# A macaron block on one core: the gated product kept in PSUM for its two halves, and a reordered ScalarE queue

## The chip, the core and the metric

The kernel runs on one core of a Trainium2 chip. The metric is device time in microseconds (us) of one execution, as the median over runs. TensorE is called PE here, VectorE DVE, ScalarE ACT, GpSimd POOL, and SyncE (which only issues DMAs) SP.

## The reference

Input x has 8 sequences of 256 tokens, 256 features each. A half-weighted gated MLP, an attention block and a second half-weighted gated MLP (same weights) follow one another. The MLP weights arrive as 4-bit codes with a scale per block of 32.

```python
def ffn(x):                       # MLP_DIM = 2048, weights dequantised from 4-bit codes * scales
    gate, up = x @ Wg.T, x @ Wu.T
    gelu = jnp.tanh(0.7978845608 * (gate + 0.044715 * gate**3)) * gate * 0.5 + gate * 0.5
    return (gelu * up) @ Wd.T
def attn(x):                      # 16 heads of 16, causal, ALiBi bias, fp32
    q, k, v = split(x @ Wqkv.T + b_qkv)
    p = softmax(where(causal, q @ k.T / 4 + bias, -1e9))
    return (p @ v) @ Wout.T + b_out
x = x + 0.5 * ffn(layernorm(x))
x = x + attn(layernorm(x))
x = x + 0.5 * ffn(layernorm(x))
```

## The kernel before

The 2048 tokens are cut into four token tiles of 512. The first MLP is f = 0 to 3, the second f = 4 to 7, a token tile each. An MLP tile has 16 hidden blocks n of 128 (N = 16 f + n). Per block PE does `gate` (6 matmuls into PSUM bank GATE), `up` (6 into bank UP) and, one block later, `down` (12 matmuls into the two ACC banks). Accuracy comes from splitting operands into a high and a low half: weights and normalised x as two f16 parts, the hidden product as two f32r parts. So each hidden block needs four steps off PE: `gelu` on ACT (L448, bank GATE to buffer T), `inter` on DVE (L669, T = UP * scale * T), `inter_high` on ACT (L452, ih = T rounded) and `inter_low` on DVE (L674, il = T - ih). il and T lie at the same address. For f > 0 there is one GATE and one UP bank: `gate` of the next block waits for `gelu_done`, `up` (L885) for `inter_done`, and `down` for both halves.

During f = 0 the weights are dequantised on the way (DVE `dequant`, ACT `w_high`, POOL `w_low`), with the SP queue loading codes and scales. A common power-of-two scale of the gate and up weights is found first (`scale_bounds`, `scale_factors` on DVE, from `sca`, two loads that ACT issues) and taken back in `gelu` and `inter` through `w_down`.

The order of all work is written out by hand: five instruction streams loop over half tiles c = -4 to 11 (`STEPS`), and in each over four steps u, two hidden blocks per step. With the MLP tiles f = 2 to 5 runs the attention of batch c = 0 to 7: 16 heads in 8 pairs, two pairs per step. A pair passes twice through the two SCORE banks: `scores` (PE L969) followed by `maxima` (DVE L709 to L713, mask and row maximum), and later, transposed with the maximum subtracted, `scores_t` (PE L1005 to L1010) followed by `exps` (ACT L491, Pf), `p_high` (ACT L498, Ph = f16 of Pf), `p_low` (POOL L398, Pl) and `values` (PE L1028). As both use the SCORE banks, each of them waits for the reader of the one before. `context_sums` and `context_scaled` (DVE) normalise into `cx`, which `transpose_ctx` (PE) reads once per batch. ACT swaps its function table twice per step (GELU at L448, exponential at L538), 1.28 us each.

ACT's part of a step, in program order (extras of single steps left out):

```python
gelu(N); inter_high(N); gelu(N + 1); act.activation(warm[:], ..., ACT.Exp)
inter_high(N + 1)
exps(c, 2 * u);     p_high(c, 2 * u)
exps(c, 2 * u + 1); p_high(c, 2 * u + 1)
```

PE's part: `gate(n0)`, `scores`, `up(n0)`, [`v_project`, `transpose_ctx` or `qk_project`], `down`, `scores`, `gate(n0+1)`, [`transpose_att`], `up(n0+1)`, `values`, `scores_t(2u)`, `down`, [`qk_project`, `transpose_max` or `out_project`], `scores_t(2u+1)`. At the last step of an MLP tile the two halves of the next normalised x are transposed through GATE and UP (`transpose_y`).

Of the kernel before, what the change touches and what calls it, by code (L numbers as in the profile page):

```python
# [17 lines left out]
ALU = mybir.AluOpType  # L18
# [30 lines left out]
def macaron_kernel(nc, x, gate_pk, gate_sc, up_pk, up_sc, down_pk, down_sc, wqkv, bqk, bv, wout, bout, aux, out):  # L49
    ctx = ExitStack()  # L50
    with ctx:
# [47 lines left out]
        ring = (cursor[0] + 31) // 32 * 32  # L99
        T, cursor[0] = place("T", [P, 2, TILE], F32, ring)  # L100
        il, _ = place("il", [P, 2, TILE], F32R, ring)
# [6 lines left out]
        Tx, e = place("Tx", [P, 2, TILE], F32, cursor[0] - 2 * 2 * 384 * 4 + 2048)  # L108
        ilx, _ = place("ilx", [P, 2, TILE], F32R, e - 2 * TILE * 4)
        ihx, _ = place("ihx", [P, 2, TILE], F32R, e)  # L110
# [3 lines left out]
        cx = sb("cx", [P, 2, D], F32)  # L114
# [29 lines left out]
        sc_top = sem("sc_top")  # L144
        x_first = [sem(f"x_first{h}") for h in range(2)]
# [138 lines left out]
        def _(sp):  # L284
            xv = x.rearrange("b (s p) d -> p (b s) d", p=P)
            ov = out.rearrange("b (s p) d -> p (b s) d", p=P)
            for r in range(len(ROUNDS)):
                if r >= 2:
                    sp.wait_ge(dec1, 2 * (r - 1))
                if r == 0:  # L290
                    for h in range(2):
                        sp.dma_start(X[:, 2 * h:2 * h + 2, :], xv[:, 2 * h:2 * h + 2, :]).then_inc(x_first[h], 16)
# [134 lines left out]
        def _(act):  # L427
# [14 lines left out]
            def gelu(N):  # L442
                act.wait_ge(g_ready, N + 1)
                if N >= NT:
                    act.wait_ge(d_done, N - 1)
                elif N >= 4:
                    act.wait_ge(d_done, N - 3)
                act.activation(ring((T, Tx), N), ps[:, gate_bank(N), :], ACT.Gelu_apprx_tanh, scale=w_down[:, 0:1]).then_inc(gelu_done, 1)  # L448

            def inter_high(N):  # L450
                act.wait_ge(inter_done, N + 1)
                act.activation(ring((ih, ihx), N), ring((T, Tx), N), ACT.Copy).then_inc(hi_done, 1)  # L452
# [53 lines left out]
            for w in range(2):  # L506
                act.dma_start(sca[:, w, :], (gate_sc, up_sc)[w][0::HD, :].rearrange("b (c j) -> b c j", j=P)).then_inc(sca_in, 16)
# [6 lines left out]
            w_high(2)  # L514
            for c in STEPS:
                f, odd = tile_of(c), c % 2
                for u in range(4):
# [3 lines left out]
                    gelu(N)  # L521
                    if N == 0:
# [47 lines left out]
        def _(dve):  # L570
# [30 lines left out]
            def scale_bounds():  # L601
# [5 lines left out]
                dve.tensor_tensor(scd[:], identb[:].unsqueeze(1).to_broadcast([P, 2, P]),  # L607
                                  scm[:].unsqueeze(2).to_broadcast([P, 2, P]), ALU.mult).then_inc(scd_done, 1)

            def scale_factors():  # L610
# [6 lines left out]
                dve.tensor_scalar(scm[:], scp[:].bitcast(F32), 2.0 ** -100, None, ALU.max).then_inc(sc_top, 1)  # L617
# [569 lines left out]
```

## Time and profile before

| what | us |
|---|---|
| median of 3 runs (723.29 to 724.61) | 724.49 |
| the profiled execution | 724.23 |
| its span, first to last instruction | 722.4 |
| busy in the span: PE, DVE, ACT, POOL | 679.8, 477.0, 429.2, 195.3 |

The profiled execution is 1.8 us longer than its span, for what lies around the instructions. Busy time is the union of an engine's instructions. The ends of matmuls are modelled, and neighbours overlap, so a wait on PE shows shorter than it is. In a row of the timeline the first number is the start from the span's start, the second the duration, and brackets give the idle time of the engine just before and what ended it.

### The profile page before, as it was taken

The page shows a single profiled execution, that of the slowest core. Times are in us where ns is not written, and L with a number is a line of the kernel's source. Part 1 is how long each engine was busy: PE and PEld are TensorE (multiplying, and loading weights), DVE is VectorE, ACT ScalarE, POOL GpSimd, SP SyncE. Part 2 cuts the span into 40 slices and gives each one's busy share as a digit, 9 for nine tenths or more (in the row PEclk, how much of TensorE's full clock was granted, in tenths as well). Part 3 has the DMA queues.
Part 4 walks back from the last instruction along what each step waited for, and adds up shares of the span by engine and source line. Part 5 has one row for each costly group of instructions (what it writes and reads, how often), then busy time and mean ns, then how long its engine had stood idle before and what let it go on. Part 6 is the DMA issues. An engine that isn't in the chain of part 4 may idle for free.

```text
span 722.4 us, 13063 instructions
## 1 busy us (share of the span) xinstructions
PE 679.8 (94%) x5037; PEld 476.2 (66%) x5037; DVE 477.0 (66%) x985; ACT 429.2 (59%) x634; POOL 195.3 (27%) x171
## 2 busy tenths in 40 slices
PE   5886899999989999999999999999999999999996
PEld 2454566767666777677677677686666676666664
DVE  6995964478767778667787676887757453354333
ACT  2542533343786877877877877877877863333332
POOL 3544500010343243323424324323341420000000
PEclk9998999999999999999999999999999999999999
DMA  2552000332403302203302304205200000000000
GB/s 94 181 180 68 30 8 1 44 44 37 53 2 46 45 2 46 46 2 45 46 1 46 45 2 64 27 1 78 43 2 1 2 31 1 1 0 30 1 1 30
DMA packets 25184, 25.80 MB, mean 36 GB/s; under 512 B 2595, under 2 KB 23331, under 8 KB 25123
## 3 DMA queue, kind: packets, MB, share of 16 engines
q1 hardware_dynamic: 24850, 24.83, 18.2%
q8 instruction: 41, 0.67, 0.4%
q14 instruction: 21, 0.16, 0.1%
q10 hardware_dynamic: 272, 0.13, 0.1%
HBM read 9.93 MB, written 2.10 MB: 17 GB/s over the span
## 4 chain that ended last, share of the span: by engine, by line
PE 57%; DVE 19%; ACT 12%; issue 9%; DMA 1%; POOL 1%; ACTq 0%; DVEq 0%
PE ps L856 31%; PE ps L907 5%; PE ps L909 5%; PE ps L910 5%; DVE T L669 4%; ACT Pf L491 4%; ACT L448 3%; DVE dT L651 2%; DVE ps L709 2%; PE ps L1005 2%; DVE il L674 2%; PE ps L1051 2%; ACT T L448 2%; PE ps L1028 1%; DVE wf L661 1%
## 5 line engine op out<-in xcount | busy, mean ns | idle before, releaser
L856 PE MATMUL ps<-yT,WU 128*128 128x512 f16 x768 | 188.0, 381 | 4.9 <-POOL WU L376 4.9
L856 PE MATMUL ps<-yT,WG 128*128 128x512 f16 x762 | 187.2, 382 | 0.5 <-DVE yT L598 0.3
L669 DVE SCALAR_TENSOR_TENSOR T<-ps,w_down,T 128x512 f32<-128x512 f32 x120 | 89.7, 748 | 103.9 <-PE ps L856 81.7
L398 POOL TENSOR_TENSOR Pl<-Pf,Ph 128x768 f16<-128x768 f32 x64 | 105.6, 1652 | 189.4 <-ACT Ph L498 189.1
L907 PE MATMUL ps<-WD,ih 128*128 128x256 f32 x480 | 149.9, 312 | 3.7 <-POOL WD L376 2.0
L452 ACT ACTIVATE ih<-T 128x512 fp32r<-128x512 f32 x120 | 75.7, 631 | 124.7 <-DVE T L669 124.7
L448 ACT ACTIVATE T<-ps,w_down 128x512 f32<-128x512 f32 x120 | 82.3, 685 | 89.2 <-PE ps L856 88.0
L909 PE MATMUL ps<-WD,ih 128*128 128x256 f32 x480 | 134.9, 281 | 0.0
L910 PE MATMUL ps<-WD,il 128*128 128x256 f32 x480 | 134.7, 281 | 0.0
L856 PEld LDWEIGHTS ps<-yT,WU 128*128 128x128 f16 x768 | 74.0, 98 | 88.7 <-POOL WU L376 6.1
L674 DVE TENSOR_TENSOR il<-T,ih 128x512 fp32r<-128x512 f32 x120 | 83.2, 693 | 50.2 <-ACT ih L452 49.7
L856 PEld LDWEIGHTS ps<-yT,WG 128*128 128x128 f16 x762 | 67.9, 98 | 67.2 <-issue 2.2
L907 PEld LDWEIGHTS ps<-WD,ih 128*128 128x128 f32 x480 | 90.5, 189 | 12.4 <-POOL WD L376 3.0
L909 PEld LDWEIGHTS ps<-WD,ih 128*128 128x128 f32 x480 | 91.0, 190 | 1.4
L910 PEld LDWEIGHTS ps<-WD,il 128*128 128x128 f32 x480 | 90.0, 188 | 0.0
L709 DVE TENSOR_TENSOR ps<-ps,mask 128x512 f32<-128x512 f32 x64 | 44.4, 694 | 39.0 <-PE ps L971 39.0
L491 ACT ACTIVATE Pf<-ps,shift 128x768 f32<-128x768 f32 x64 | 56.8, 887 | 8.7 <-PE ps L1010 8.7
L498 ACT ACTIVATE Ph<-Pf 128x768 f16<-128x768 f32 x64 | 54.0, 844 | 6.0 <-ACT Pf L491 0.4
L712 DVE TENSOR_REDUCE mx<-ps 128x2 f32<-128x512 f32 x64 | 44.3, 692 | 2.2
L538 ACT ACT_TABLE_LOAD x32 | 41.1, 1283 | 0.6
L448 ACT ACT_TABLE_LOAD x32 | 41.1, 1283 | 0.6
L1005 PE MATMUL ps<-QS,KS 102*128 102x256 bf16 x128 | 28.2, 273 | 13.6 <-ACT Pf L491 8.9
(129 smaller groups left out, 898.3 us busy)
## 6 DMA issues: line engine op xcount, KB each, us to landing
QS<-HL SPq DMA_DIRECT2D x48, 128.0 KB, 4.4
KS<-HL SPq DMA_DIRECT2D x48, 128.0 KB, 4.3
out<-X SPq DMA_DIRECT2D x8, 256.0 KB, 2.6
X<-in_x SPq DMA_DIRECT2D x1, 1536.0 KB, 7.0
wqs<-in_wqkv SPq DMA_DIRECT2D x1, 768.0 KB, 4.4
X<-in_x SPq DMA_DIRECT2D x2, 256.0 KB, 3.2
pk<-in_gate_pk SPq DMA_DIRECT2D x4, 128.0 KB, 2.7
sc<-in_gate_sc SPq DMA_DIRECT2D x4, 128.0 KB, 2.8
```

Source lines behind the costliest of these rows:

```text
L398: pool.tensor_tensor(Pl[:, p % 2], Pf[:, p % 2], Ph[:, p % 2], ALU.subtract).then_inc(pl_done, 1)
L448: act.activation(ring((T, Tx), N), ps[:, gate_bank(N), :], ACT.Gelu_apprx_tanh, scale=w_down[:, 0:1]).then_inc(gelu_done, 1)
L452: act.activation(ring((ih, ihx), N), ring((T, Tx), N), ACT.Copy).then_inc(hi_done, 1)
L491: act.activation(Pf[:, p % 2], ps[:, SCORE:SCORE + 2, 0:384], ACT.Exp, bias=shift[:, 0:1]).then_inc(exp_done, 1)
L498: act.activation(Ph[:, p % 2], Pf[:, p % 2], ACT.Copy).then_inc(ph_done, 1)
L669: dve.scalar_tensor_tensor(out=t, in0=ps[:, up_bank(N), :], scalar=w_down[:, 1:2], in1=t, op0=ALU.mult, op1=ALU.mult).then_inc(inter_done, 1)
L674: dve.tensor_tensor(ring((il, ilx), N), ring((T, Tx), N), ring((ih, ihx), N).bitcast(F32), ALU.subtract).then_inc(lo_done, 1)
L709: dve.tensor_tensor(part, part, mask[:].unsqueeze(1).unsqueeze(1).to_broadcast([P, 2, 2, P]), ALU.add).then_inc(s_masked, 1)
L856: mm = pe.matmul(out, w[:, a, kt, col], b(kt), start=(kt == 0 and j == 0), stop=(kt == KT - 1 and j == 2))
L907: pe.matmul(o, ring((ih, ihx), N)[:, tok], WD[:, n, 0, :], start=(n == 0 and s % 2 == 0), stop=False, skip_group_check=True)
L909: pe.matmul(o, ring((ih, ihx), N)[:, tok], WD[:, n, 1, :], start=False, stop=False, skip_group_check=True)
L910: mm = pe.matmul(o, ring((il, ilx), N)[:, tok], WD[:, n, 0, :], start=False, stop=(n == NT - 1), skip_group_check=True)
```

## The change

- `inter` multiplies UP by T and leaves the product in bank UP, without a scale; `inter_high` (ACT) and `inter_low` (DVE) both read it there. `up`, and `transpose_y` into UP, now wait for `lo_done`. `gelu` now waits for `inter_done` of the block two back instead of `d_done`; the wait for `down` goes to the two halves' writers. T, il, Tx, ihx and ilx get memory of their own.
- The scale that `inter` applied is applied in `x_update`, through `w_down[:, 1:2]`.
- On ACT `exps(c, 2u)` goes ahead of `inter_high(N+1)`, and `p_high(c, 2u+1)` behind the `gelu` of the next step.
- On DVE `negative_max` goes behind `inter(N+1)`. `cx` has two buffers, and the first quarter's `context_scaled` moves from step 2 to step 1.
- SP issues the two `sca` loads first, ACT the first two loads of x. `scale_factors` has two operations fewer ahead of the first `dequant`; `w_down` is computed behind it, by two small operations.

```diff
-        T, cursor[0] = place("T", [P, 2, TILE], F32, ring)
-        il, _ = place("il", [P, 2, TILE], F32R, ring)
+        T = sb("T", [P, 2, TILE], F32)
+        il = sb("il", [P, 2, TILE], F32R)
...
-        cx = sb("cx", [P, 2, D], F32)
+        cx = sb("cx", [P, 2, 2, D], F32)
...
             def gelu(N):
                 act.wait_ge(g_ready, N + 1)
                 if N >= NT:
-                    act.wait_ge(d_done, N - 1)
+                    act.wait_ge(inter_done, N - 1)
...
             def inter_high(N):
                 act.wait_ge(inter_done, N + 1)
+                if N >= NT:
+                    act.wait_ge(d_done, N - 1)
...
-                act.activation(ring((ih, ihx), N), ring((T, Tx), N), ACT.Copy).then_inc(hi_done, 1)
+                act.activation(ring((ih, ihx), N), ps[:, up_bank(N), :], ACT.Copy).then_inc(hi_done, 1)
...
                     gelu(N)
+                    if u == 0 and batch(c - 1):
+                        p_high(c - 1, 7)
+                    if u > 0 and batch(c):
+                        p_high(c, 2 * u - 1)
...
+                    if batch(c):
+                        exps(c, 2 * u)
+                    inter_high(N + 1)
                     if last:
                         y_high(f + 1, 0, GATE)
-                    inter_high(N + 1)
                     if batch(c):
-                        exps(c, 2 * u)
                         p_high(c, 2 * u)
...
                     if batch(c):
                         exps(c, 2 * u + 1)
-                        p_high(c, 2 * u + 1)
...
-                dve.tensor_scalar(scm[:], scp[:].bitcast(F32), 2.0 ** -100, None, ALU.max).then_inc(sc_top, 1)
+                dve.reciprocal(scm[:], scp[:].bitcast(F32)).then_inc(sc_top, 1)
                 dve.wait_ge(sc_top, 3)
-                dve.tensor_scalar(w_down[:], scm[:], 1.0 / (Y_UP * W_UP), None, ALU.mult).then_inc(sc_top, 1)
-                dve.reciprocal(scm[:], scm[:]).then_inc(sc_top, 1)
...
             def inter(N):
                 dve.wait_ge(u_ready, N + 1)
                 dve.wait_ge(gelu_done, N + 1)
-                t = ring((T, Tx), N)
-                dve.scalar_tensor_tensor(out=t, in0=ps[:, up_bank(N), :], scalar=w_down[:, 1:2], in1=t, op0=ALU.mult,
-                                         op1=ALU.mult).then_inc(inter_done, 1)
+                up = ps[:, up_bank(N), :]
+                dve.tensor_tensor(up, up, ring((T, Tx), N), ALU.mult).then_inc(inter_done, 1)
 
             def inter_low(N):
                 dve.wait_ge(hi_done, N + 1)
-                dve.tensor_tensor(ring((il, ilx), N), ring((T, Tx), N), ring((ih, ihx), N).bitcast(F32),
+                if N >= NT:
+                    dve.wait_ge(d_done, N - 1)
...
+                dve.tensor_tensor(ring((il, ilx), N), ps[:, up_bank(N), :], ring((ih, ihx), N).bitcast(F32),
                                   ALU.subtract).then_inc(lo_done, 1)
...
                 if f == 0 and n >= 2:
-                    pe.wait_ge(inter_done, N - 1)
+                    pe.wait_ge(lo_done, N - 1)
                 if f > 0 and n > 0:
-                    pe.wait_ge(inter_done, N)
+                    pe.wait_ge(lo_done, N)
...
                     if odd and u == 3 and f + 1 < 2 * TILES:
-                        pe.wait_ge(inter_done, NT * (f + 1))
+                        pe.wait_ge(lo_done, NT * (f + 1))
                         transpose_y(f + 1, 1, UP)
```

ACT's queue from the last exponential of step 0 to the last of step 1, before (T and ih are the buffers named above, Pf and Ph the exponentials and their high part, MT the transposed maxima, HL, Vx and yTa attention operands):

```order
L491 ACTIVATE Pf<-ps,shift 128x768 [waits st_ready]
L498 ACTIVATE Ph<-Pf 128x768 [waits exp_done]
L465 ACTIVATE HL<-ps 128x512 [waits qk_rest]
L448 ACT_TABLE_LOAD [waits d_done]
L448 ACTIVATE T<-ps,w_down 128x512 [waits g_ready]
L452 ACTIVATE ih<-T 128x512 [waits inter_done]
...
L434 ACTIVATE yTa<-ps 128x512 [waits xt_a]
L452 ACTIVATE ih<-T 128x512 [waits inter_done]
L491 ACTIVATE Pf<-ps,shift 128x768 [waits pl_done,st_ready]
L498 ACTIVATE Ph<-Pf 128x768 [waits exp_done,pv_done]
L484 ACTIVATE MT<-ps 24x256 [waits m_rows,mt_ready]
L491 ACTIVATE Pf<-ps,shift 128x768 [waits pl_done,st_ready]
```

The same place with the change:

```order
L495 ACTIVATE Pf<-ps,shift 128x768 [waits st_ready]
L469 ACTIVATE HL<-ps 128x512 [waits qk_rest]
L448 ACT_TABLE_LOAD [waits inter_done]
L448 ACTIVATE T<-ps,w_down 128x512 [waits g_ready]
L502 ACTIVATE Ph<-Pf 128x768 [waits exp_done]
L456 ACTIVATE ih<-ps 128x512 [waits d_done,inter_done]
...
L434 ACTIVATE yTa<-ps 128x512 [waits xt_a]
L495 ACTIVATE Pf<-ps,shift 128x768 [waits pl_done,st_ready]
L456 ACTIVATE ih<-ps 128x512 [waits d_done,inter_done]
L502 ACTIVATE Ph<-Pf 128x768 [waits exp_done,pv_done]
L488 ACTIVATE MT<-ps 24x256 [waits m_rows,mt_ready]
L495 ACTIVATE Pf<-ps,shift 128x768 [waits pl_done,st_ready]
```

The copy to Ph now stands behind the GELU, and the exponential (Pf) ahead of the copy to ih.

PE's queue at the second `up` of step 1, with the change (L920 is now L935, L856 L871); before, the row of `up` read `[waits inter_done]`:

```order
L871 MATMUL ps<-yT,WG 128x512 [waits gelu_done]
L871 MATMUL ps<-yT,WG 128x512 x5
L935 MATMUL ps<-ident,yn 128x128 [waits yn_a,qk_lo]
L935 MATMUL ps<-ident,yn 128x128 x3
L871 MATMUL ps<-yT,WU 128x512 [waits lo_done]
L871 MATMUL ps<-yT,WU 128x512 x5
```

PE's order itself is unchanged; `up` waits for one ACT and one DVE operation more.

## Rows read from the trace of the kernel before

**Rows 1.** Windows: busy of PE, PEld, DVE, ACT, POOL; granted clock, DMA share, GB/s.

```profile
300.00:400.00 100.00, 96.45 (x826) 71.62 (x823) 75.36 (x164) 76.91 (x110) 35.99 (x27) 1.00 0.20 29
600.00:660.00 60.00, 59.89 (x363) 40.22 (x362) 27.05 (x47) 19.95 (x31) 1.22 (x2) 1.00 0.03 10
```

**Rows 2.** Waits: waiter, releaser, total us, times, longest.

```profile
ACT ih L452 <- DVE T L669: 124.7, 114, 3.0
PEld ps L1005 <- issue: 15.8, 23, 1.2
PE ps L1005 <- ACT Pf L491: 8.9, 12, 1.0
```

**Rows 3.** Timeline, PE, 300 to 330: scores products that came late, an even batch.

```profile
300.03 0.18 PE L1028 MATMUL ps<-Vx,Pl 128*128 128x49 bf16 x1
...
300.29 0.28 PE L1005 MATMUL ps<-QS,KS 102*128 102x256 bf16 x1
...
300.63 0.38 PE L1010 MATMUL ps<-identb,mask 128*128 128x256 bf16 x2
...
303.33 0.27 PE L1005 MATMUL ps<-QS,KS 102*128 102x256 bf16 x1 [0.66 <-ACT Pf L491]
...
303.88 1.46 PE L856 MATMUL ps<-yT,WG 128*128 128x512 f16 x6
305.43 0.27 PE L969 MATMUL ps<-KS,QS 99*128 99x256 bf16 x1
...
312.92 0.27 PE L1005 MATMUL ps<-QS,KS 102*128 102x256 bf16 x1 [0.30 <-issue]
...
329.46 0.27 PE L1005 MATMUL ps<-QS,KS 102*128 102x256 bf16 x1 [0.86 <-ACT Pf L491]
```

**Rows 4.** Timeline, ACT, step 1 of the same batch, 293 to 303.

```profile
293.00 0.84 ACT L498 ACTIVATE Ph<-Pf 128x768 f16<-128x768 f32 x1
...
294.35 1.28 ACT L448 ACT_TABLE_LOAD   x1
295.64 0.69 ACT L448 ACTIVATE T<-ps,w_down 128x512 f32<-128x512 f32 x1
297.21 0.63 ACT L452 ACTIVATE ih<-T 128x512 fp32r<-128x512 f32 x1 [0.89 <-DVE T L669]
...
301.77 0.63 ACT L452 ACTIVATE ih<-T 128x512 fp32r<-128x512 f32 x1 [0.84 <-DVE T L669]
302.31 0.88 ACT L491 ACTIVATE Pf<-ps,shift 128x768 f32<-128x768 f32 x1
```

**Rows 5.** Timeline, same step: low half on DVE; second `up` and `values` on PE.

```profile
297.88 0.69 DVE L674 TENSOR_TENSOR il<-T,ih 128x512 fp32r<-128x512 f32 x1 [0.70 <-ACT ih L452]
```

```profile
298.15 1.46 PE L856 MATMUL ps<-yT,WU 128*128 128x512 f16 x6
299.45 0.19 PE L1028 MATMUL ps<-Vx,Ph 128*128 128x49 bf16 x1
```

**Rows 6.** Groups by form, whole span: count, busy us, mean ns, idle before.

```profile
L669 DVE SCALAR_TENSOR_TENSOR T<-ps,w_down,T 128x512 f32<-128x512 f32 x120 | 89.7, 748 | 103.9 <-PE ps L856 81.7
L709 DVE TENSOR_TENSOR ps<-ps,mask 128x512 f32<-128x512 f32 x64 | 44.4, 694 | 39.0 <-PE ps L971 39.0
```

```profile
L434 ACT ACTIVATE yTa<-ps 128x512 fp32r<-128x512 f32 x8 | 4.6, 574 | 0.0
L644 DVE TENSOR_TENSOR yTa<-ps,yTa 128x512 fp32r<-128x512 f32 x8 | 5.4, 680 | 0.0
```

**Rows 7.** Timeline, an MLP tile without attention: low half, the next `up`.

```profile
633.50 0.69 DVE L674 TENSOR_TENSOR il<-T,ih 128x512 fp32r<-128x512 f32 x1 [0.70 <-ACT ih L452]
...
634.58 1.46 PE L856 MATMUL ps<-yT,WU 128*128 128x512 f16 x6
```

**Rows 8.** Timeline, the start: scale loads' wait on DVE, one of the factors' operations.

```profile
6.45 0.42 DVE L604 TENSOR_REDUCE scm<-sca 128x2 f32<-128x256 f32 x1 [6.45 <-DMA sca<-in_up_sc]
...
9.54 0.17 DVE L617 TENSOR_SCALAR scm<-scp 128x2 f32<-128x2 f32 x1
```

More of the change, by code:

```diff
@@ L144, in macaron_kernel @@
         sc_top = sem("sc_top")
+        sc_back = sem("sc_back")
         x_first = [sem(f"x_first{h}") for h in range(2)]
@@ L290, in _ @@
                 if r == 0:
-                    for h in range(2):
-                        sp.dma_start(X[:, 2 * h:2 * h + 2, :], xv[:, 2 * h:2 * h + 2, :]).then_inc(x_first[h], 16)
+                    for w in range(2):
+                        sp.dma_start(sca[:, w, :], (gate_sc, up_sc)[w][0::HD, :].rearrange("b (c j) -> b c j", j=P)).then_inc(sca_in, 16)
                 sp.dma_start(pk[:, r % 2, 0:columns(r)], codes(r)).then_inc(pk_in[r % 2], 16)
@@ L444, in gelu, with inter_high @@
                 if N >= NT:
+                    act.wait_ge(inter_done, N - 1)
+                elif N >= 4:
+                    act.wait_ge(inter_done, N - 3)
+                act.activation(ring((T, Tx), N), ps[:, gate_bank(N), :], ACT.Gelu_apprx_tanh, scale=w_down[:, 0:1]).then_inc(gelu_done, 1)
+            def inter_high(N):
+                act.wait_ge(inter_done, N + 1)
+                if N >= NT:
                     act.wait_ge(d_done, N - 1)
@@ L504, in context_high @@
                 act.activation(CT[:, 0], ps[:, MISC, :].rearrange("p (k t) -> p k t", k=KT), ACT.Copy).then_inc(ct_hi, 1)
-            for w in range(2):
-                act.dma_start(sca[:, w, :], (gate_sc, up_sc)[w][0::HD, :].rearrange("b (c j) -> b c j", j=P)).then_inc(sca_in, 16)
+            xv = x.rearrange("b (s p) d -> p (b s) d", p=P)
+            for h in range(2):
+                act.dma_start(X[:, 2 * h:2 * h + 2, :], xv[:, 2 * h:2 * h + 2, :]).then_inc(x_first[h], 16)
             act.wait_ge(const_init, 7)
@@ L514, in _ @@
             w_high(2)
+            act.wait_ge(sc_back, 2)
             for c in STEPS:
@@ L606, in scale_bounds @@
                 dve.wait_ge(scm_done, 1)
-                dve.tensor_tensor(scd[:], identb[:].unsqueeze(1).to_broadcast([P, 2, P]),
-                                  scm[:].unsqueeze(2).to_broadcast([P, 2, P]), ALU.mult).then_inc(scd_done, 1)
+                dve.scalar_tensor_tensor(out=scd[:], in0=scm[:].unsqueeze(2).to_broadcast([P, 2, P]), scalar=2.0 ** -100,
+                                         in1=identb[:].unsqueeze(1).to_broadcast([P, 2, P]), op0=ALU.max,
+                                         op1=ALU.mult).then_inc(scd_done, 1)
             def scale_factors():
@@ L681, in x_update @@
                     xt = X[:, s:s + 2, :]
-                    dve.scalar_tensor_tensor(out=xt, in0=ps[:, ACC + h, :].rearrange("p (t d) -> p t d", t=2), scalar=0.5,
+                    dve.scalar_tensor_tensor(out=xt, in0=ps[:, ACC + h, :].rearrange("p (t d) -> p t d", t=2),
+                                             scalar=w_down[:, 1:2],
                                              in1=xt, op0=ALU.mult, op1=ALU.add).then_inc(x_done, 1)
@@ L740, in context_scaled @@
                 k = QUARTERS * c + qq
-                if qq == 0 and c > 0:
-                    dve.wait_ge(ct_ready, c)
+                if qq == 0 and c > 1:
+                    dve.wait_ge(ct_ready, c - 1)
                 dve.wait_ge(red_done, k + 1)
                 dve.wait_ge(rc_done, k + 1)
-                dve.tensor_tensor(cx[:, :, 64 * qq:64 * qq + 64].rearrange("p q (h d) -> p q h d", h=4),
+                dve.tensor_tensor(cx[:, c % 2, :, 64 * qq:64 * qq + 64].rearrange("p q (h d) -> p q h d", h=4),
                                   cs[:].rearrange("p (q h) d -> p q h d", q=2),
@@ L764, in _ @@
             dequant(0)
+            result_factors()
             normalise(0)
@@ L795, in _ @@
                         qk_remainder(c + 2, 0)
-                    if u == 2 and batch(c):
-                        context_scaled(c, 0)
                     if u == 2 and batch(c - 1):
@@ L801, in _ @@
                         maxima(j, p + 1)
+                    if u == 3 and batch(c + 2):
+                        qk_low(c + 2, 0)
+                    inter(N + 1)
                     if u == 1 and batch(c):
@@ L805, in _ @@
                         negative_max(c + 1, 0)
-                    if u == 3 and batch(c + 2):
-                        qk_low(c + 2, 0)
-                    inter(N + 1)
                     for r in rounds_at(f, n0 + 1):
@@ L815, in _ @@
                         context_sums(k, q // 2)
[L816 to L817 removed]
+                        context_scaled(k, q // 2)
                     inter_low(N + 1)
```

22 lines of the change are left out of this document (10 added, 12 removed).

## The prediction

> **What bounds the kernel now.** I read the windows first: PE is busy 96.45 of 100 us while MLP and attention run together, and 59.89 of 60 us where the MLP runs alone [rows 1]. So PE sets the time; DVE and ACT at 75 and 77% only matter where PE waits for them. The second view is the list of waits: PE's waits of the mixed stretch stand at the scores products, mainly `scores_t` (L1005), whose waits are released by the exponential on ACT or put down to "issue" [rows 2]. The third is PE's timeline over one batch, to see what each wait costs [rows 3].
>
> A wait is longer than its bracket says. Where nothing is waited for, a matmul record begins 0.16 us before the modelled end of the one ahead: `up` runs from 298.15 to 299.61 and `values` begins at 299.45 [rows 5]. So the brackets 0.66, 0.30 and 0.86 stand for 0.82, 0.46 and 1.02 us of lost time [rows 3]. Two more rows show none but start late: 300.29 by 0.24 us, as the last product of `values` ends, modelled, at 300.21 (an unhindered start would be 300.05); and 305.43 by 0.25 us, as the `gate` ahead ends at 305.34 (unhindered 305.18) [rows 3]. An even batch so loses 0.24 + 0.82 + 0.25 + 0.46 + 1.02 = **2.79 us** in five places. An odd batch repeats the first four of these at 0.24, 0.82, 0.53 and 0.46 us, **2.05 us**, and has a token tile's end in place of the fifth. Over eight batches that is 4 × (2.79 + 2.05) = **19.4 us**, the most that the reordering can win there.
>
> What makes these five late? ACT's row at step 1 tells: the GELU stands behind a table load that stands behind Ph (0.84 us); then ACT idles 0.89 us for the product on DVE, and later again 0.84 us, before it reaches the exponential at 302.31, though its scores were done at about 301.0 (the end of L1010's two) [rows 3, 4]. In the whole span ACT idles 124.7 us for L669 [rows 2].
>
> **The change, part by part.**
>
> *Ph behind the next GELU.* The table load and the GELU start about 0.75 us earlier (0.84 less the overlap with the next instruction). Ph then runs from 295.6 to 296.4 by that shift, in the 0.89 us in which ACT idled [rows 4], so it costs nothing where DVE needs at least 0.8 us for the product. Who waits for Ph: POOL's Pl and then `values`, at 299.45 [rows 5]; Pl, some 1.65 us long, ends near 298.2, so `values` keeps about 1.2 us of slack.
>
> *Exponential ahead of ih(N+1).* At step 1 it can start at about 300.8 instead of 302.31, as soon as its scores are there, and ends near 301.7. The next `scores_t` could start, unhindered, near 302.3, after `down` and `transpose_max`: the 0.82 us go. At step 3 the same holds for 1.02 us. Behind it ih(N+1) and il(N+1) come some 0.5 us later than they would; they are next needed by the following step's first `up` and `down`, which start over 1.5 us after them.
>
> *Product in PSUM.* `inter` loses its scalar and its SBUF output. The nearest row is L709, in place in PSUM, 694 ns against 748. ih from PSUM: L434, 574 ns against 0.63 us. il from PSUM: L644, 680 ns against 0.69 us [rows 4 to 6]. The chain of the three gets 0.12 us shorter. The Trainium skill, VectorE: DVE Perf Modes, section on the TRN2 errata, gives VectorE a fixed 120 cycles on a PSUM source against 58 on SBUF, 65 ns more per operation. By that each il would be slower by 0.065 us, and the sum, with one tight place per batch, about 0.5 us higher. L644 and the il of rows 5 do not show it here, so the sum goes by the rows.
>
> *UP held until il is done.* This is the new wait. Without attention the next `up` starts at 634.58, and il ended at 634.19; less 0.12 us for the shorter chain, some 0.5 us of slack [rows 7]. So no loss there, 48 blocks (f = 1, 6, 7) at nothing, with the cover of `down` and `gate` on PE. With attention the tight place is step 1: il would end at 298.57 by the old order, after `up` at 298.15 [rows 5]. With the GELU 0.75 us earlier the product can start earlier by 0 to 0.75 us; DVE has `maxima` and `qk_low` ahead of it, which leave it some room, so I take 0.6. With 0.12 us for the shorter chain il ends near 297.85, a margin of 0.2 to 0.3 us. The other steps have an attention product on PE ahead of the second `up` or earlier inputs, and more slack. As il is earlier by 0.6 us, so are the `maxima` behind it on DVE: the 0.24 and 0.46 us before `scores_t(2u)` go too.
>
> *What stays or is new.* ACT now has ih(N+1), Ph(2u) and at steps 1 and 3 the copy to MT between the two exponentials, so the second one ends just when the next step's `scores` want it: I estimate 0.1 to 0.15 us of stall at three steps of a batch, and 0.1 to 0.2 us at the tight `up` and at the tile's end, where `transpose_y` into UP now waits for il behind the exponential. Together about 0.55 us per batch, 4.4 us in all. **Net of the mixed stretch: 19.4 - 4.4 = 15.0 us.** Bounds: 0 new stalls (19.4) and half of the old ones back in other places (9.7 less 2).
>
> *Token tile ends without attention* (f = 1 to 2 and 6 to 7): the second `transpose_y` waits for ih and il beyond the product, 1.3 us, of which `down` and the first transposes hide about 0.9. Plus 0.4 us twice, **+0.8 us**.
>
> *The start.* Two operations of 0.17 us (L617 and L619) go from ahead of the first `dequant`, about 0.3 us [rows 8]. Two small ones come behind it, 0.17 us, ahead of `normalise`. The scale loads, which DVE awaits until 6.45, go first on SP; what that brings no row shows: between 0 and about 0.9 us, if SP issues them as fast as it issues its other loads. During f = 0 DVE is nearly full, and 16 products 0.05 us shorter are worth 0 to 0.9 us. I take **-0.5 us and -0.5 us**, and keep 0 and -2 for the range.
>
> *Moved at nothing:* `negative_max` (hidden, as `transpose_max` comes after a whole `down`), the second `cx`, the scalar pointer in `x_update`. If that cover went, `negative_max` would add its 0.8 us once per half batch.
>
> **Sum:** -15.0 + 0.8 - 1.0 = -15.2 us. Against the profiled execution, 724.23 us, that is **709.0 us**; the median before, 724.49, is 0.04% away from it, so it is forecast for the median as well.
>
> **The rivals.**
>
> *The freed time is lost to the next wait (20%).* ACT's order per step is as long as before, two table loads included, and its chain exponential, table load, GELU, product, ih, GELU, exponential has margins of 0.1 to 0.3 us in my replay. If they are used up, half of the 19.4 us comes back as waits of `scores` on the second exponential: 724.2 - 9.7 + 2 = 716.5 us. For it: ACT at 77%. Against it: the 124.7 us of idle ACT time [rows 1, 2].
>
> *All stalls go (12%).* No new ones, start at its better bound: 724.2 - 19.4 + 0.8 - 2 = 703.6 us.
>
> *Nothing moves (7%).* The waits put down to "issue" are not ACT's, and the rest is covered by the wait for UP: 721 to 726 us.
>
> *Slower: one UP bank, held through three operations (6%).* If an operation on PSUM next to PE's writes takes longer than the rows say, every `up` waits. It decides from 0.16 us per operation, as three of them use up the 0.5 us of slack [rows 7]. At 0.3 us each, 48 blocks lose 0.4 us, 19 us, and the mixed stretch loses about 0.8 us in each of 8 batches: 709.0 + 19 + 6.4 = 734 us. Against it: L709 already works in place in PSUM at 694 ns while PE is 96% busy [rows 1, 6]. The Trainium skill, Perfetto Trace Analysis, section Optimizing Tensor Performance, wants independent matmul groups to rotate through PSUM banks so that their evacuation overlaps the next group; this change goes against that rule, and by it the rival would be the forecast. Rows 7 show the one bank enough, by those 0.5 us.
>
> **How the numbers follow.** Forecast 55%, then 20, 12, 7 and 6% as above. 709.0 us is the likeliest. The range, **702.5 to 718 us**, takes in the bounds of the forecast, most of "all stalls go" and the better half of the second rival. A measurement tells about 0.2%, 1.4 us, from no change: faster 0.90, same 0.04, slower 0.06.
>
> **What would show it.** Right: PE busy 98 to 99% in 200 to 500; no wait above 0.5 us at `scores_t`; ACT's idle time for the product down from 124.7 to below 60 us; two batches nearly 4 us shorter. Wrong: `up` (now L871) waiting for il; `scores` waiting for the exponential by more than 0.2 us in every step; `inter` above 0.75 us. A granted clock below full outside the first 80 us would upset all of it.

## The result, and the profile after

The changed kernel takes **701.06 us** (median of 4 runs, 700.37 to 702.77); the kernel before, run beside it, 723.89 us (718.85 to 724.61). The ratio is **0.970, 95% interval 0.966 to 0.975**: faster by 22.8 us where 15.2 were forecast, and 1.4 us below the range. The profiled execution took 701.1 us, its span 699.3. In later rounds the kernel before had medians of 720.99, 721.37 and 721.54 us (25, 7 and 12 runs), and beside the second of these the changed kernel took 702.04: a ratio of 0.9735 [0.9696, 0.9774], 19.3 us. Part of the 22.8 is a base that came out long.

The windows that answer to [rows 1]; columns as there:

```profile
300.00:400.00 100.00, 99.44 (x865) 74.23 (x864) 80.42 (x168) 78.99 (x115) 36.60 (x28) 1.00 0.25 33
600.00:660.00 60.00, 58.81 (x354) 39.06 (x353) 25.74 (x45) 19.23 (x31) 1.22 (x2) 1.00 0.03 10
```

PE went from 96.45 to 99.44 us in the mixed stretch, and lost 1.1 us where the MLP runs alone. The waits of the whole span, for [rows 2], say what is left:

```profile
ACT ih L456 <- DVE ps L682: 88.0, 78, 2.5
PE ps L871 <- DVE il L690: 3.1, 4, 1.0
PE ps L865 <- DVE il L690: 2.7, 5, 0.8
```

PE now waits for the low part at a second `up` (L871) and at transpositions (L865), and between 200 and 560 us no scores product starts more than 0.11 us late. ACT's idle time for the product fell from 124.7 to 88.0 us only, but inside 200 to 560 us it is 11.7 (45.0 before): the rest lies in tiles without attention, where it costs nothing.

To see where the time went, I cut both spans at the first operation of each `x_update` on DVE, the end of a token tile:

| stretch | before | after | difference | forecast |
|---|---|---|---|---|
| start and tile f = 0 | 101.66 | 92.78 | -8.9 | -1.0 |
| f = 1 | 74.85 | 75.20 | +0.3 | +0.4 at its end |
| f = 2 to 5, mixed | 407.40 | 390.98 | -16.4 | -15.0 |
| f = 6 and 7 | 133.98 | 136.25 | +2.3 | +0.4 at one end |
| behind the last `x_update` | 4.5 | 4.1 | -0.4 | 0 |

The miss is the first tile, f = 0. Its windows from 55 to 70 us (columns as in rows 1), of the kernel before and then of the changed one:

```profile
55.00:60.00 5.00, 1.47 (x6) 0.51 (x6) 5.00 (x13) 1.53 (x4) 3.58 (x3) 1.00 0.39 131
60.00:65.00 5.00, 3.31 (x14) 2.94 (x15) 1.05 (x2) 0.00 (x0) 1.64 (x1) 0.58 0.27 88
65.00:70.00 5.00, 5.00 (x24) 2.80 (x22) 1.19 (x2) 2.14 (x4) 1.48 (x2) 0.74 0.00 0
```

```profile
55.00:60.00 5.00, 3.65 (x23) 2.28 (x22) 4.89 (x10) 1.35 (x4) 1.41 (x2) 1.00 0.52 161
60.00:65.00 5.00, 5.00 (x31) 3.16 (x29) 3.81 (x6) 2.91 (x5) 2.72 (x2) 1.00 0.16 52
65.00:70.00 5.00, 5.00 (x34) 3.62 (x33) 5.00 (x9) 2.48 (x4) 2.47 (x2) 1.00 0.31 107
```

Before, PE worked 1.47 us of 5 and then ran at a granted clock of 0.58 and 0.74 (a mix of 1.2 and 2.4 GHz); after, the clock stays at 1.00. PE's waits, of the kernel before (55 to 65 us) and then of the changed one (53 to 62 us), say whom it waited for at `down`:

```profile
PE ps L907 <- POOL WD L376: 4.7, 1, 4.7
```

```profile
PE ps L922 <- POOL WD L376: 1.4, 1, 1.4
```

What GpSimd did there is in its timeline, and beside it DVE's, both of the kernel before:

```profile
56.84 4.80 POOL L376 TENSOR_TENSOR WD<-wf,WD 128x256 fp32r<-128x256 f32 x2 [1.42 <-ACT WD L439]
```

```profile
56.57 0.68 DVE L674 TENSOR_TENSOR ilx<-Tx,ihx 128x512 fp32r<-128x512 f32 x1
57.17 0.74 DVE L669 SCALAR_TENSOR_TENSOR T<-ps,w_down,T 128x512 f32<-128x512 f32 x1
57.83 0.74 DVE L651 TENSOR_SCALAR dT<-pk 128x512 int32<-128x512 int32 x2
58.50 0.75 DVE L655 TENSOR_SCALAR dU<-dT 128x512 int32<-128x512 int32 x2
59.17 1.28 DVE L661 SCALAR_TENSOR_TENSOR wf<-dU,sc 128x512 f32<-128x512 f16 x2
60.37 0.68 DVE L674 TENSOR_TENSOR il<-T,ih 128x512 fp32r<-128x512 f32 x1
```

GpSimd subtracts the low parts of the `down` weights, round 13. Of its 4.80 us the first operation took 1.00, beside DVE's low part of 56.57, and the second 3.84 (57.80 to 61.64): it lasted through all seven operations in which DVE dequantised round 14 and made the next low part, back to back (57.83 to 61.05). I call this the lockout. In the changed kernel the same two operations took 0.73 us each, 1.41 for the pair:

```profile
55.39 1.41 POOL L376 TENSOR_TENSOR WD<-wf,WD 128x256 fp32r<-128x256 f32 x2 [1.41 <-ACT WD L439]
```

The Trainium skill, SBUF — State Buffer, section Who interferes with whom, has the rule: DVE and GpSimd share one pair of SBUF ports as an exclusive lock, and a DVE instruction with two SBUF inputs contends with a GpSimd instruction that reads SBUF, one with at most one SBUF input (outside certain fast modes) doesn't. The low part had two SBUF inputs (T, ih) and now has one (ih), and the runs below agree: where it overlaps a GpSimd operation it takes 1.27 us with two and 0.69 with one. So the experiments set a theory **PORT** (the product in PSUM takes DVE's low part out of GpSimd's way) against others.

### The profile page after: what moved, and what is told of

The parts are those of the page before. It is cut to its first block, busy times and chain, and to the rows that moved or that the text cites. A ratio compares the mean times of both kernels' runs of the same rounds, so it can differ in the third digit from the quotient of the medians.

```text
span 699.3 us, 13312 instructions
## 1 busy us (share of the span) xinstructions
PE 672.9 (96%) x5037; PEld 473.3 (68%) x5037; DVE 476.9 (68%) x985; ACT 422.0 (60%) x634; POOL 186.6 (27%) x171
## 4 chain that ended last, share of the span: by engine, by line
PE 88%; DVE 8%; DMA 1%; issue 1%; ACT 1%; POOL 1%; DVEq 0%; SPq 0%
PE ps L871 47%; PE ps L922 8%; PE ps L924 8%; PE ps L925 8%; PE ps L1043 3%; PE ps L1020 2%; PE ps L984 2%; PE ps L1025 2%; DVE dT L664 2%; PE ps L1066 2%; PE ps L965 1%; DVE wf L674 1%; PE ps L865 1%; DVE il L690 1%; DVE ps L682 1%
## 5 line engine op out<-in xcount | busy, mean ns | idle before, releaser
L871 PE MATMUL ps<-yT,WU 128*128 128x512 f16 x768 | 187.6, 380 | 6.8 <-POOL WU L376 3.6
L871 PE MATMUL ps<-yT,WG 128*128 128x512 f16 x762 | 185.8, 380 | 0.1
L682 DVE TENSOR_TENSOR ps<-ps,T 128x512 f32<-128x512 f32 x120 | 83.6, 697 | 91.7 <-PE ps L871 87.4
L871 PEld LDWEIGHTS ps<-yT,WU 128*128 128x128 f16 x768 | 73.1, 98 | 91.5 <-DVE il L690 5.3
L690 DVE TENSOR_TENSOR il<-ps,ih 128x512 fp32r<-128x512 f32 x120 | 82.7, 689 | 64.5 <-ACT ih L456 47.6
L456 ACT ACTIVATE ih<-ps 128x512 fp32r<-128x512 f32 x120 | 71.5, 596 | 89.1 <-DVE ps L682 88.0
L871 PEld LDWEIGHTS ps<-yT,WG 128*128 128x128 f16 x762 | 67.9, 97 | 65.5 <-issue 0.5
```

Source lines behind the costliest of these rows:

```text
L456: act.activation(ring((ih, ihx), N), ps[:, up_bank(N), :], ACT.Copy).then_inc(hi_done, 1)
L682: dve.tensor_tensor(up, up, ring((T, Tx), N), ALU.mult).then_inc(inter_done, 1)
L690: dve.tensor_tensor(ring((il, ilx), N), ps[:, up_bank(N), :], ring((ih, ihx), N).bitcast(F32), ALU.subtract).then_inc(lo_done, 1)
L871: mm = pe.matmul(out, w[:, a, kt, col], b(kt), start=(kt == 0 and j == 0), stop=(kt == KT - 1 and j == 2))
```

## Experiments

Beside the times, each run is read by the end of its first tile, f = 0, and the length of its mixed stretch, f = 2 to 5, both as in the table above, from the profiled execution. The "profiled" time is that execution's.

| kernel | median us | profiled us | end of f = 0 | mixed |
|---|---|---|---|---|
| before | 723.89 | 724.23 | 101.66 | 407.40 |
| e1_start | 719.77 | 721.24 | 98.56 | 407.17 |
| e2_psum | 718.67 | 718.79 | 93.64 | 406.78 |
| e3_order | 709.99 | 709.74 | 97.26 | 397.95 |
| e4_guard | 718.50 | 719.06 | 97.00 | 406.80 |
| after_again | 702.04 | 703.08 | 94.70 | 391.04 |
| e6_bank | 696.98 | 696.61 | 91.77 | 391.08 |
| e7_last | 698.32 | 698.01 | 92.48 | 388.18 |
| e8_both | 694.22 | 694.07 | 92.00 | 388.31 |
| e5_collide | 702.61 | 701.87 | 93.58 | 390.97 |
| e10_sbuf | 719.50 | 719.50 | 97.75 | 402.76 |
| e11_ph | 706.95 | 706.76 | 92.08 | 397.37 |
| e12_exp | 698.84 | 698.67 | 92.85 | 388.09 |
| before_b, c, d | one run each | 724.51, 720.30, 723.42 | 101.85, 98.00, 100.33 | 407.43, 407.25, 407.39 |

### The change in pieces

**e1_start**: the kernel before with `sca` first on SP, the cheaper factors and `result_factors` alone (product and order as before).

> The change's new start alone, in the kernel before (scale loads first on SP, two operations out of the way of the first dequant). Measured: the time, and when the first tile ends (start of its x_update, 101.66 us before, 92.78 after the whole change). Theory PORT: in the kernel before, GpSimd's second low-part subtraction of round 13 (L376, 3.84 us) stood locked while DVE dequantised round 14, since GpSimd came to it some 0.3 us late, held up by DVE's subtractions with two inputs in SBUF; PE waited for it and then ran at 0.58 and 0.74 of its clock. The start alone shifts DVE and GpSimd alike, so the lockout stays: 0.5 us less, 723.4 to 724, tile end near 101.2. Theory START: the earlier start alone sets the two engines apart: tile end near 93 and 715.5 to 716.5 us. Theory CHANCE: the slow piece comes and goes by itself in any kernel with these stages: the runs of one kernel scatter by 5 us or more.

Its ratio to the kernel before is 0.9975 [0.9947, 1.0002]: no difference that these runs can tell, in line with half a us. Its f = 0 ended at 98.56, without a long GpSimd operation (1.69 us for the pair), neither as PORT nor as START had it, with a granted clock of 0.66 in 55 to 60. Its ten runs lie between 717.76 and 723.26, so CHANCE wasn't excluded.

**e2_psum**: the product, high copy and low part through PSUM, and `up` held for the low part; nothing else.

> The product in PSUM alone (with the tiles that it needs and the wait of up for the low part), in the kernel before. Theory PORT: DVE's low-part subtraction now has one input in SBUF, GpSimd's subtractions of 512 columns take 2.3 to 2.5 us the pair instead of 2.7 to 2.85, the second one of round 13 ends before DVE's dequant of round 14, PE does not wait 4.7 us for it and its granted clock stays at 1.00 in 55 to 70 us: the first tile ends at 93.5 to 95, 7 us earlier. Theory START: it stays at 101.7. Both: three tile starts without attention lose 1.0 us each, and with ACT's old order up waits for the low part in steps of the mixed stretch, so the rest is 2 to 10 us longer: PORT gives 719 to 727 in all, START 726 to 734; what decides is the first tile's end.

The first tile ended at 93.64, as PORT had it, and the time was slightly below its range; GpSimd's pairs of 512 columns took 2.47 and 2.33 us instead of 2.85 and 2.70. The first of them, of the kernel before and then of e2_psum:

```profile
47.52 2.85 POOL L376 TENSOR_TENSOR WG<-wf,WG 128x512 f16<-128x512 f32 x2 [2.02 <-ACT WG L439]
```

```profile
47.18 2.47 POOL L375 TENSOR_TENSOR WG<-wf,WG 128x512 f16<-128x512 f32 x2 [2.02 <-ACT WG L438]
```

The mixed stretch didn't move (406.78), and f = 1, 6 and 7 got longer by 1.1, 1.3 and 1.1 us. **Alone, the product in PSUM is worth 0.6 us in the mixed stretch.**

**e3_order**: ACT's and DVE's new orders and the second `cx`; product in SBUF.

> The new orders alone (ACT: Ph behind the next GELU, exponential ahead of the copy of the high part; DVE: product ahead of negative_max, second cx), with the product in SBUF as before and the old start. Both theories leave the first tile as it was (end near 101.7). The mixed stretch: by the prediction's sum the order brings nearly all of it, 15 us less; as up is not held here until the low part is done, it may be up to 2 us better than that: 706 to 710 us. If the product in PSUM is what frees ACT (its copy from PSUM 35 ns shorter, DVE's chain 0.1 us shorter), the order alone brings 8 us or less: 716 us or more.

709.99 us is the edge of the first outcome, and the stretch got 9.4 us shorter, neither 15 nor 8: so order 9.4, PSUM 0.6, both together 16.4. **Some 6 us belong to neither alone.** The group of the low part shows why, DVE between 200 and 560 us (count, busy us, mean ns, idle before), of the kernel before, of e3_order and of the changed kernel:

```profile
L674 DVE TENSOR_TENSOR il<-T,ih 128x512 fp32r<-128x512 f32 x57 | 38.8, 681 | 16.3 <-ACT ih L452 16.0
```

```profile
L678 DVE TENSOR_TENSOR il<-T,ih 128x512 fp32r<-128x512 f32 x58 | 58.0, 999 | 29.1 <-ACT ih L452 29.1
```

```profile
L690 DVE TENSOR_TENSOR il<-ps,ih 128x512 fp32r<-128x512 f32 x59 | 40.7, 689 | 32.8 <-PE ps L925 16.8 <-ACT ih L456 15.9
```

The new order delays Ph, with it GpSimd's Pl, and puts Pl beside the low part: 31 low parts overlap a GpSimd operation by over 0.1 us in e3_order and 31 in the changed kernel (12 before, none of them Pl). In e3_order those take 1.27 us on average, the others 0.69; in the changed kernel 0.69 either way. PE pays for it: by the prediction's measure of a late start, the scores products between 200 and 560 us are late by 20.7 us in sum before, by 11.0 in e3_order and by 2.1 with the change. The order makes the collision and PSUM takes it away.

**e10_sbuf**: the direct test, the changed kernel with only the place of the product undone:

```
- dve.tensor_tensor(up, up, ring((T, Tx), N), ALU.mult)
+ dve.tensor_tensor(ring((T, Tx), N), up, ring((T, Tx), N), ALU.mult)
...
- act.activation(ring((ih, ihx), N), ps[:, up_bank(N), :], ACT.Copy)
+ act.activation(ring((ih, ihx), N), ring((T, Tx), N), ACT.Copy)
```

with `inter_low` reading T too and `gelu` waiting for `lo_done`.

> The changed kernel with its orders, waits and start, but the product is written to SBUF again (into the GELU's tile), and the high copy and the low part read it there; up is still held until the low part is done. Theory PORT: the low part has two inputs in SBUF again and meets GpSimd's Pl, which the new order has put beside it: its mean in the mixed stretch (200 to 560 us) goes from 0.69 to about 1.0 us (1.25 us where the two overlap), the stretch gets 7 to 15 us longer, and the first tile ends at 96 us or later: 711 to 722 us in all. Rival COPY (what the product in PSUM brings beside the order is ACT's shorter copy, 0.59 against 0.63 us, and DVE's shorter product): the low part stays at 0.69 us, the stretch gets 1 to 3 us longer: 702 to 705 us.

719.50 us (717.76 to 723.26): 17.5 to 18.4 us lost against the two measurements of the changed kernel, and 0.9971 [0.9944, 0.9998] of the kernel before beside it. The rival COPY falls. The low part, same view:

```profile
L690 DVE TENSOR_TENSOR il<-T,ih 128x512 fp32r<-128x512 f32 x58 | 57.8, 996 | 31.1 <-ACT ih L456 31.0
```

The mixed stretch is 11.8 us longer: here `up` is held for the slow low part, which it isn't in e3_order, and PE waits for it there (5.8 us in ten brackets); the GELU's wait for `lo_done` ends none of ACT's idle times. So **PORT is shown in the mixed stretch.** The first tile ends 5.0 us later, but the granted clock fell in this run and not in the changed kernel's first profile, so that comparison has to wait for after_again, below.

**e11_ph** and **e12_exp** each undo one step of ACT's order in the changed kernel:

```
  gelu(N)
- if u == 0 and batch(c - 1): p_high(c - 1, 7)
- if u > 0 and batch(c): p_high(c, 2 * u - 1)
...
  exps(c, 2 * u + 1)
+ p_high(c, 2 * u + 1)
```

```
- exps(c, 2 * u)
  inter_high(N + 1)
+ exps(c, 2 * u)
```

(in e12 with the copy of the next x, `y_high`, ahead of both at a tile's end, as before)

> The changed kernel with the second high copy Ph again directly behind its exponential, ahead of the next GELU (that one step of ACT's order undone). By the prediction's step the GELU then starts 0.75 us later at every step, the product and the low part with it, and up at the tight step and the scores products behind it wait: most of the 0.24, 0.25 and 0.46 us places come back and up waits for the low part: 5 to 10 us more, 706 to 712 us. If the earlier GELU is worth nothing by itself: 701 to 703 us.

> The changed kernel with the copy of the high part ahead of the exponential again at every step (that one step of ACT's order undone). By the prediction's step the exponential waits again for the product: as the GELU is 0.75 us earlier now, half of the 0.82 and 1.02 us comes back, some 5 us in eight batches, less the 0.8 us that each of four tile ends gains: 701 to 706 us. If the order of the two is worth nothing by itself, only the tile ends show: 697.5 to 699.5 us.

Ph behind the GELU is worth 6.4 us of the mixed stretch, as the prediction's step had it. The exponential ahead of the copy is worth nothing: with the old order of the two the stretch is **2.9 us shorter**, 388.09, and no scores product in it starts more than 0.11 us late with either order. Between the two outcomes forecast, the second held.

### The first tile: lockout, clock or chance

**e4_guard**: the kernel before, plus

```
  def dequant(r):
+     if r == 14:
+         dve.wait_ge(w_lo, 2 * 14)
```

> The kernel before with one line more: DVE waits, before it dequantises round 14, until GpSimd has done both low parts of round 13. Theory PORT: DVE loses up to 0.8 us there, GpSimd's second subtraction takes 0.7 to 1.0 us instead of 3.84, PE's wait of 4.7 us falls to 1.5 and the clock stays at 1.00: the first tile ends at 94 to 95.5 and the time is 716 to 718 us. Theories START and CHANCE: no gain, 724 to 725 us, the first tile ends at 101.7 to 102.5.

718.50 us, ratio 0.9959 [0.9933, 0.9986]; ten runs between 717.9 and 721.08, while 9 of the 25 of the kernel before beside them are above 723.5. But e1_start's ten runs, without the guard, stay below 723.5 as well, so the times alone don't show that the guard is what keeps the long runs away; its profile has no lockout (1.69 us for the pair). The profiled f = 0 ended at 97.00, later than PORT's 94 to 95.5, at a clock of 1.00 from 40 to 80 us, but after 0.72 in 10 to 20 and 0.94 in 20 to 30. e2_psum, at 1.00 in all of these windows, ends its f = 0 3.4 us earlier; how much of that is the clock, this pair doesn't tell.

**e5_collide**: the changed kernel, GpSimd's second subtraction of round 13 held with `pool.wait_ge(dec1, 2 * 14 + 1)`.

> The changed kernel with one wait more: GpSimd holds its second subtraction of round 13 until DVE has done the first operation of the dequant of round 14, so that it arrives while DVE is under way, as it did in the profiled kernel before. Theory PORT: it is locked out until DVE comes to an operation that leaves the port, so it takes 3 us or more instead of 0.7, PE waits 3 to 4 us more for it in front of down, and the first tile ends at 96 to 101 us: 704.5 to 709 us, in all runs. Rival (the wait of the kernel before was a chance of that run, not made by where the two meet): it takes 0.7 to 1.0 us, only the shift of 0.7 us is lost: 701.5 to 703 us.

The rival held: no lockout, f = 0 0.8 us later than in the first profile. GpSimd waited at most for the operation under way, and DVE's next one was held instead:

```profile
56.82 0.77 POOL L378 TENSOR_TENSOR WD<-wf,WD 128x256 fp32r<-128x256 f32 x1 [0.74 <-DVE dT L666]
```

```profile
56.93 1.27 DVE L670 TENSOR_SCALAR dU<-dT 128x512 int32<-128x512 int32 x2
```

The first `dU` took 0.94 us instead of 0.41. So "arriving while DVE is under way" isn't what locks GpSimd out for 3 us. The next question is whether the unaltered kernel does it every time.

> The kernel before, unaltered, one more profile. Theory TIE (GpSimd's second subtraction of round 13 and DVE's first dequant operation of round 14 come to the port within some tens of ns, and whoever is first keeps the other out): a run of 723.5 us or more has a GpSimd subtraction of over 3 us at about 57 us from the start and its first tile ends at 100.5 to 102 us; a run of 722 us or less has 0.7 to 1.0 us there and a first tile that ends at 96 to 99 us. Rival CLOCK (the long runs differ by the granted clock alone): the subtraction takes over 3 us in both or in neither.

> As before_b: a second profile of the kernel before, with the same two theories.

> As before_b: a third profile of the kernel before, with the same two theories.

GpSimd's timeline of before_b (724.51 us) and before_c (720.30 us):

```profile
57.06 4.80 POOL L376 TENSOR_TENSOR WD<-wf,WD 128x256 fp32r<-128x256 f32 x2 [1.42 <-ACT WD L439]
```

```profile
56.74 1.69 POOL L376 TENSOR_TENSOR WD<-wf,WD 128x256 fp32r<-128x256 f32 x2 [1.41 <-ACT WD L439]
```

The lockout comes and goes in the unaltered kernel: 3.84 us again in before_b, 0.73 us in before_c, and f = 0 ends at 101.85 and 98.00. TIE holds for these two, and CLOCK falls by them. TIE doesn't cover before_d, whose 723.42 us lie between its two groups, with no long operation; its f = 0 ends at 100.33 after several pieces of low clock (0.88 in 40 to 45, 0.83 in 55 to 65, 0.79 in 80 to 85). So a long first tile came with the lockout in two profiles and with a low clock alone in a third. In the two profiles with the lockout GpSimd's second operation starts 35 and 34 ns ahead of DVE's first `dT` by the records; in before_c 0.39 us ahead, in e10_sbuf 15 ns, with the product in PSUM at least 0.23 us ahead or, in e5_collide, behind, and there is none. So a near tie belongs to it, but doesn't suffice; what decides, and why GpSimd then stands through seven of DVE's instructions, the runs don't settle.

**after_again** asks whether the changed kernel is free of it.

> The changed kernel once more, unaltered, as the measure for the three beside it on this chip. Theories PORT and CHANCE both: 700 to 703 us. PORT: the tile ends at f = 0 fall within 1.5 us of 92.8 in every run, as DVE's work on the MLP block leaves GpSimd's port alone; so the runs scatter by under 3 us, where those of the kernel before fall in two groups, 718.2 to 722.1 and 723.6 to 725.7 us.

702.04 us; runs 700.49 to 703.58, 3.1 us apart, a narrow miss of the 3 us. Its f = 0 ended at 94.70, which misses the 1.5 us: GpSimd's pair took 1.41 us here too, but the granted clock was 0.50 in 55 to 60 and 0.87 in 60 to 65, where the first profile had 1.00, and the tile ended 1.9 us later. This makes it the right partner for e10_sbuf, whose clock fell about as much. Both runs' windows (columns as in rows 1), after_again and then e10_sbuf:

```profile
55.00:60.00 5.00, 4.20 (x16) 2.96 (x15) 4.33 (x9) 0.94 (x3) 1.41 (x2) 0.50 0.46 154
60.00:65.00 5.00, 5.00 (x27) 2.93 (x26) 1.90 (x3) 2.33 (x4) 1.91 (x2) 0.87 0.15 52
```

```profile
55.00:60.00 5.00, 3.60 (x15) 2.46 (x14) 5.00 (x12) 1.38 (x3) 1.69 (x2) 0.59 0.40 131
60.00:65.00 5.00, 5.00 (x23) 2.82 (x22) 1.46 (x3) 1.73 (x3) 0.51 (x1) 0.72 0.24 82
```

The kernels differ in the place of the product (and the GELU's wait that goes with it), and f = 0 ends at 97.75 in e10_sbuf against 94.70: **in the first tile the place is worth 3.1 us at a like clock**, by one pair of profiles. after_again had a further piece of low clock (0.68 in 10 to 20, e10_sbuf 1.00), which would make this too small, if anything.

The fall of the clock stays a chance of each run, but not an even one. Between 50 and 70 us it fell in 7 of the 8 profiles with the product in SBUF (all but e4_guard) and in 2 of the 9 with the product in PSUM (after_again and e7_last). Why the place matters to it, no run tests. The lockout wasn't seen in any profile with the product in PSUM.

### A version that beats both

The one bank of `up` costs at the second `up` of tiles 1, 6 and 7, where no `down` stands ahead. Of the changed kernel:

```profile
633.40 1.47 PE L871 MATMUL ps<-yT,WU 128*128 128x512 f16 x6 [0.85 <-DVE il L690]
```

**e6_bank** rotates two banks where attention doesn't need the second:

```
- return SCORE + 1 if N < NT and N % 2 else UP
+ return SCORE + 1 if N % 2 and (N <= NT + 1 or N >= 6 * NT) else UP
...
- if f > 0 and n > 0: pe.wait_ge(lo_done, N)
+ if f > 0 and n > 0 and N != NT + 1: pe.wait_ge(lo_done, N - 1 if f > 5 else N)
+ if N == 6 * NT + 1: pe.wait_ge(exp_done, 8 * B)
```

(and the transposition at the ends of tiles 0 and 6 waits for one low part less).

> The changed kernel, with two banks in turn for up where attention does not need the second one (block 1 of tile 1, and tiles 6 and 7), so that up does not wait for the low part of the block ahead. Theory ONE BANK (the 1.0 us at the second up of tiles 1, 6 and 7, and 0.6 us at the end of tile 6, come from the one bank that the product now stays in): 3 to 3.6 us less than the changed kernel, 697.0 to 698.5 us; the second up of these tiles starts without a wait. Rival NEXT WAIT (down of block 0 follows the second up and needs the same low part): the wait only moves to down, 0 to 0.5 us gained.

**e7_last** puts `inter_high(N + 1)` ahead of `exps(c, 2 * u)` only where `last` holds.

> The changed kernel, with the high copy ahead of the exponential again in the one step that ends a token tile in the mixed stretch (four places), where the transposition into UP waits for the low part. Theory ORDER: ACT idles 0.7 us there before the exponential, the copy fits in, and the four waits of 0.8 to 0.9 us go: 2.5 to 3.2 us less, 698 to 698.7 us. Rival: the exponential starts later by what the copy takes and the next scores wait for it: 0 to 1 us gained.

**e8_both** has both.

> Both edits together (two banks where they are free; the high copy first at a token tile's end). If both theories hold, the gains add, as they lie in different stretches: 5.5 to 6.8 us less than the changed kernel, 694 to 695.7 us. If the rivals hold, 0 to 1.5 us.

e6: 696.98 (696.61 to 699.75); the same `up` in its profile, with nothing in brackets:

```profile
632.86 1.46 PE L871 MATMUL ps<-yT,WU 128*128 128x512 f16 x6
```

f = 1, 6 and 7 get 1.1, 1.4 and 1.1 us shorter than in the changed kernel, the mixed stretch stays: ONE BANK. e7: 698.32 (698.01 to 698.50); the mixed stretch is 2.9 us shorter, ORDER. ACT at a tile's end, changed kernel and then e7_last:

```profile
361.73 0.91 ACT L495 ACTIVATE Pf<-ps,shift 128x768 f32<-128x768 f32 x1 [0.72 <-PE ps L1025]
362.53 0.59 ACT L456 ACTIVATE ih<-ps 128x512 fp32r<-128x512 f32 x1
```

```profile
360.08 0.57 ACT L456 ACTIVATE ih<-ps 128x512 fp32r<-128x512 f32 x1
360.89 0.91 ACT L495 ACTIVATE Pf<-ps,shift 128x768 f32<-128x768 f32 x1 [0.24 <-PE ps L1028]
```

The copy fits into ACT's idle 0.72 us. The two add up: **e8_both takes 694.22 us** (693.92 to 696.29), 7.8 us less than the changed kernel beside it (6.6 by the fastest run of each), ratio to the kernel before 0.9633 [0.9597, 0.9669].

## Why the prediction was wrong

The direction was right, and so was the place of the main gain (PE's late scores products in the mixed stretch); the time was 8 us too high, and **the step that failed is "the start", -0.5 and -0.5 us for everything ahead of tile f = 1**: it measured -8.9.

- *The start.* "16 products 0.05 us shorter are worth 0 to 0.9 us" priced the product in PSUM by DVE's own durations. It acts on GpSimd: without the low part's second SBUF input the pairs of 512 columns take 2.47 and 2.33 us instead of 2.85 and 2.70, the pair of round 13 1.41 instead of 1.69 even without the lockout, and PE waits for them less. At a like clock that is 3.1 us (e10_sbuf against after_again). The scale loads and factors may add 0.9 us, about what was forecast for them (f = 0 ends at 93.64 in e2_psum and at 92.78 with the whole change, both at a clock of 1.00; one pair of profiles, and e1_start's time is within the scatter).
- *The profile that the sum was made against.* Another 3.7 us (101.66 against 98.00 in before_c, with a clock of 0.58 and 0.74 and of 0.62 and 0.70 in two windows) were in that execution, not in every one: it had the lockout. A lowered clock, which the changed kernel's first profile didn't have, is worth about 1.9 us (after_again against that profile). These are estimates from single profiles: the four terms add up to 9.6, where 8.9 were measured. The prediction spoke of a lowered clock in the first 80 us without asking what PE had waited for there. The 724.23 us were a long run; against before_c's 720.30 the profiled 701.1 us are 19.2 us less.
- *The mixed stretch*, -15.0: measured -16.4, right in size by luck, as two parts were wrong in opposite ways. That Ph behind the next GELU costs nothing and frees 0.75 us is right (6.4 us, e11). The exponential ahead of ih was to remove the 0.82 and 1.02 us: they went, but not by this; e12 loses nothing there, and the step costs 0.7 us at each tile's end. The order that was to bring nearly all brings 9.4 alone. And "the chain of the three gets 0.12 us shorter" missed what PSUM does here: by e10 11.8 us, because Pl now runs beside the low part. The working never looked at GpSimd's operations against DVE's; it followed Pl only as far as `values`.
- *The errata rule* of the Trainium skill, VectorE: DVE Perf Modes, section on the TRN2 errata (65 ns more for a PSUM source): the low part takes 689 ns from PSUM, and from SBUF 681 in the kernel before and 691 in e3_order where no GpSimd operation overlaps it, all in the mixed stretch; the product takes 695 ns there, as L709 had said. The 65 ns aren't seen, so the choice to go by the rows was right.
- *UP held until il is done*, "48 blocks (f = 1, 6, 7) at nothing": right for 45. The first block of a tile has no `down` ahead, so three blocks lost 1.0 us each. With the tile ends that is +2.6 us outside the mixed stretch, where +0.8 was forecast. The rule of the Trainium skill, Perfetto Trace Analysis, section Optimizing Tensor Performance, to rotate PSUM banks, by which the rival at 734 would have been the forecast, is right at those three places (e6 gains 3.7 us in these tiles, with the end of tile 6); at the other 45 blocks `up` doesn't wait for the low part.
- *Tile ends in the mixed stretch*: 0.7 to 0.9 us of wait at each, 3.1 us in four, where the estimate had 0.1 to 0.2 each; the other new stalls, 4.4 us in all with these, hardly came, so the sum came out.
- *What would show it*: PE 98 to 99% (99.4), no wait above 0.5 us at `scores_t`, batches nearly 4 us shorter in pairs came true (4.4, 4.2, 4.0 and 3.9 us a tile). ACT's idle time below 60 us didn't, as most of it lies where nothing waits for it.
- *Rivals.* "All stalls go", 703.6, was nearest to the time, but by other terms: of its 19.4 us in the mixed stretch 16.4 came, and the rest, and more, came from the first tile. "The freed time is lost to the next wait", 716.5, didn't come, but with the product in SBUF part of it does: the waits stay at the scores products in e3_order (709.99) and go to `up` in e10_sbuf (719.50).

## What to carry to other kernels

Before pricing an operand's move between SBUF and PSUM, look at what GpSimd does beside that operation, before and in the new order: an order can create a collision that a placement removes. Here the order alone brought 9.4 us in the mixed stretch, the placement alone 0.6, and both 16.4. Before summing against one profile, ask of each stretch whether it repeats: a stretch with a lowered clock, or one instruction several times longer than its siblings, calls for a second execution. A wait that is "covered" has to be looked up at the first and last turn of the loop, where the cover is missing.

## What the hardware showed that I had not expected

- GpSimd stood through seven back-to-back instructions of DVE (3.84 us for an operation of 0.73), though the Trainium skill, SBUF — State Buffer, section Who interferes with whom, lets whoever issues first hold the shared pair for the whole instruction, in DVE's 2-port modes; two of four profiles of the unaltered kernel show it. In e5_collide GpSimd got in between two of DVE's instructions.
- DVE is delayed as well: a low part of 0.69 us took 1.27 us on average, and up to 2.15, beside a GpSimd subtraction in e3_order.
- In both profiles of the changed kernel PE was busy 2.85 us of 50 to 55, with the same wait of 2.15 us for GpSimd in it. In one the granted clock stayed at 1.00; in the other it was 0.95 there and 0.50 in 55 to 60, the lower of its two levels (1.2 GHz), and that first tile ended 1.9 us later.
